# Two passes over the tokens instead of one, with the token choice run between the products for keys and values

**Profiler page.** How to read it: one execution, slowest core, us unless ns; L and a number is a source line. 1 busy time by engine, 2 the same in 40 slices (tenths; PEclk the granted TensorE clock), 3 DMA queues, 4 the chain that set the end, 5 groups by cost and what they waited for, 6 DMA issues and landing times. The chain is left out here.

```text
span 3532.8 us, 51268 instructions
## 1 busy us (share of the span) xinstructions
PE 3195.4 (90%) x16656; PEld 1485.3 (42%) x16656; DVE 2696.1 (76%) x3990; ACT 1032.0 (29%) x1454; POOL 1512.4 (43%) x1311
## 2 busy tenths in 40 slices
PE   5999999025999999999959999999999999999998
PEld 1555544011333333333324555555555555555554
DVE  4677775894666666666628899898998999989985
ACT  1333323001666666666621111111111111111111
POOL 0323332003555555555424444444444444444442
PEclk8999999556999999999979999999999999999999
DMA  5566564301322222232220101000001000010100
GB/s 191 170 202 179 189 200 146 115 0 47 84 79 79 79 79 79 79 82 81 73 82 24 31 30 33 30 27 33 30 30 33 27 33 30 30 33 27 33 21 15
DMA packets 194397, 252.71 MB, mean 72 GB/s; under 512 B 58580, under 2 KB 114260, under 8 KB 193492
## 3 DMA queue, kind: packets, MB, share of 16 engines
q1 hardware_dynamic: 177944, 245.07, 22.6%
q0 software_dynamic: 16384, 6.76, 1.0%
HBM read 154.68 MB, written 97.04 MB: 71 GB/s over the span
## 5 line engine op out<-in xcount | busy, mean ns | idle before, releaser
L1049 DVE TENSOR_REDUCE top<-ps_max 128x1 f32<-128x1024 f32 x384 | 463.3, 1222 | 232.3 <-PE ps_max L1194 229.4
L1137 ACT ACTIVATE p<-ps_exp,p_bias 128x820 f32<-128x820 f32 x512 | 482.9, 943 | 368.0 <-PE ps_exp L1232 362.4
L1243 PE MATMUL ps_out<-p,v_tok 128*33 128x410 f32 x2048 | 403.6, 515 | 0.0
L1013 POOL DMA_INDIRECT o_d<-o_rows,chosen x256 | 248.9, 972 | 342.9 <-DVE o_rows L1084 273.5
L1674 ACT ACTIVATE silu<-f_g 128x512 f32<-128x512 f32 (+1 forms) x192 | 107.8, 562 | 799.5 <-PE f_u L1743 799.5
L1232 PE MATMUL ps_exp<-q_exp,k_exp 98*128 98x410 f16 x1024 | 268.2, 344 | 43.6 <-ACT p L1137 43.6
L1743 PE MATMUL f_g<-gu,xT_lo 128*128 128x512 f16 (+1 forms) x768 | 278.7, 363 | 0.0
L1741 PE MATMUL f_g<-gu,xT_hi 128*128 128x512 f16 (+1 forms) x768 | 278.6, 363 | 0.0
L1742 PE MATMUL f_g<-gu,xT_hi 128*128 128x512 f16 (+1 forms) x768 | 278.5, 363 | 0.0
L994 POOL DMA_INDIRECT q_sel<-q_d,chosen x256 | 243.9, 953 | 79.6 <-issue 62.6
L1741 PE MATMUL f_u<-gu,xT_hi 128*128 128x512 f16 (+1 forms) x768 | 277.9, 362 | 0.0
(11 more groups left out here) (211 smaller groups left out, 6452.2 us busy)
## 6 DMA issues: line engine op xcount, KB each, us to landing
k_max<-k_d SPq DMA_DIRECT2D x192, 128.0 KB, 2.9
k_exp<-k_d SPq DMA_DIRECT2D x192, 128.0 KB, 2.5
v_d<-v SPq DMA_DIRECT2D x16, 1056.0 KB, 7.4
v_tok<-v_d SPq DMA_DIRECT2D x64, 264.0 KB
x<-in_x SPq DMA_DIRECT2D x16, 1024.0 KB, 6.2
q_d<-q SPq DMA_DIRECT2D x16, 1024.0 KB, 6.0
o_d<-zeros SPq DMA_DIRECT2D x16, 1024.0 KB, 8.1
a_in<-o_d SPq DMA_DIRECT2D x64, 256.0 KB, 2.6
```

The costliest lines, as they stand in the source:

```text
L1013: pool.indirect_dma_start(o_rows, bass.IndirectOffsetOnAxis(ap=con["chosen"][0:n, t, h:h + 1], axis=0), o_rows_of[u][0:n, t, :], None).the ...
L1049: ve.tensor_reduce(top[:, t, half:half + 1], ps[:, :, :].rearrange("p a n -> p (a n)"), AX.X, ALU.max, negate=True).then_inc(max_done, 1)
L1137: act.activation(p32[k % PB][:, :, :], ps_exp[:, :, 0:NQ], ACT.Exp, bias=con["p_bias"][:, 0:1], scale=scale).then_inc(p_done, 1)
L1243: last = pe.matmul(ps_out[at:at + VCOLS, 0:NQ], v_tok[u][:, t, :], p32[k % PB][:, s, :], start=k == 0, stop=k == STEPS - 1)
```

**Starting point.**

| what | value |
|---|---|
| time, median of 3 runs | 3537.55 us (3536.14 to 3539.56) |
| time of the profiled execution | 3534.74 us |
| its span | 3532.8 us |
| TensorE busy | 3195.4 us, 90% |
| VectorE busy | 2696.1 us, 76% |
| ScalarE busy | 1032.0 us, 29% |
| GpSimd busy | 1512.4 us, 43% |
| TensorE, first 10 of 40 slices (tenths busy) | 5999999025 |
| granted clock, first 10 slices (tenths) | 8999999556 |

**Reference program.**

```python
mod = (_silu(L0_c) @ L0_wmod).reshape(L0_c.shape[0], 6, 1, -1)
sa, ca, ga, sb, cb, gb = (mod[:, 0], mod[:, 1], mod[:, 2], mod[:, 3], mod[:, 4], mod[:, 5])
h = _layernorm(x, axis=-1) * (1 + ca) + sa
Q, K, V = proj(Wq, bq), proj(Wk, bk), proj(Wv, bv)        # per head: BH = 64, L = 2048, hd = 32
query_norms = jnp.linalg.norm(Q, axis=2)
_, top_idx = jax.lax.top_k(query_norms, top_u)            # top_u = 409
scores = jnp.einsum('bud,bld->bul', Q_sel, K) * scale
out_sel = jnp.einsum('bul,bld->bud', softmax(scores), V)
out_full = out_full.at[jnp.arange(BH)[:, None], top_idx].set(out_sel)   # zeros elsewhere
x = x + ga * (out @ Wo.T + bo)
h = _layernorm(x, axis=-1) * (1 + cb) + sb
h = jax.nn.silu(fp4_linear(h, w_gate)) * fp4_linear(h, w_up)
x = x + gb * fp4_linear(h, w_down)
```

**Modification.**

`prepare` and `project` become `queries`, a first pass over the 16 blocks that makes only the first two of six modulation vectors, the normalised tokens, the queries and their norms, and stores the tokens' high and low parts to memory. The centring moves from VectorE to ScalarE, as a scale and a shift that GpSimd works out in four operations where it had two; the squares move to ScalarE too. Tokens have three buffers. `keys_values` is a second pass over the same tokens, first the two blocks still on the chip and then the stored ones. Between its products stand the other four modulation vectors, the 31 rounds of the choice (on 128 rows of 1024 norms, the halves added by a small TensorE product), the ranks, the lists and the weight units, one unit in the first slot and two in each later one from the ninth on, with two buffers. `attend` now loads the feed-forward weights, in its slots 3 to 8, and zeroes the output of each batch while it works on the one before. Semaphores of the early part are cleared behind a barrier.

```diff
+    def clear_sems(self):
+
+        self.nc.clear_and_free_semaphores(self.used)
+        self.nc.all_engine_barrier()
...
+def queries(nc, keep, io, scratch, con, proj, h_hi, h_lo):
+    BLOCKS = B * L // N
+    PER_B = L // N
+    PROJ_IN = {2: 1, 6: 2, 9: 3}
+    PROJ_AT = {5: 1, 8: 2, 11: 3}
...
+                def load(n):
+                    need(sp, h_turned, (n - 2) * KC)
+                    sp.dma_start(xt[n % 3][:, :, :], x_blocks[n]).then_inc(x_loaded[n % 3], 16)
...
+                for n in range(BLOCKS):
+                    if n < BLOCKS - 2:
+                        spill(n)
+                    if n + 3 < BLOCKS:
+                        load(n + 3)
+                    if n in PROJ_IN:
+                        load_weights(PROJ_IN[n])
+                    if n >= 2:
...
+                def inverse_deviation(n):
+                    need(pool, xhat_done, n)
+                    pool.wait_ge(mv_done, n + 1)
+                    pool.tensor_scalar(rstd[:, :], mv[:, :, 1], EPS, None, ALU.add).then_inc(var_eps, 1)
+                    pool.wait_ge(var_eps, n * 3 + 1)
+                    pool.tensor_tensor(rstd[:, :], rstd[:, :], half[:, :], ALU.pow).then_inc(var_eps, 1)
+                    pool.wait_ge(var_eps, n * 3 + 2)
+                    pool.tensor_tensor(shift[:, :], mv[:, :, 0], rstd[:, :], ALU.mult).then_inc(var_eps, 1)
+                    pool.wait_ge(var_eps, n * 3 + 3)
+                    pool.tensor_scalar(shift[:, :], shift[:, :], -1.0, None, ALU.mult).then_inc(rstd_done, 1)
+
+                def low_of_h(n):
+                    for k in range(2):
+                        half_of = slice(k * KC // 2, (k + 1) * KC // 2)
+                        pool.wait_ge(hhi_done, n * 2 + k + 1)
+                        pool.tensor_tensor(h_lo[n % 2][:, half_of, :], h32[:, half_of, :], h_hi[n % 2][:, half_of, :],
+                                           ALU.subtract).then_inc(hlo_done, 1)
+
+                inverse_deviation(0)
+                inverse_deviation(1)
+                low_of_h(0)
+                for n in range(BLOCKS):
+                    if n + 2 < BLOCKS:
+                        inverse_deviation(n + 2)
+                    if n + 1 < BLOCKS:
+                        low_of_h(n + 1)
...
+                for n in range(BLOCKS):
+                    if n + 2 < BLOCKS:
+                        moments(n + 2)
+                    take_queries(n, 0)
+                    if n in PROJ_AT:
+                        low_of_weights(PROJ_AT[n])
+                    take_queries(n, 1)
+                    if n >= 1:
+                        norms(n - 1)
+                    take_queries(n, 2)
+                    take_queries(n, 3)
...
+                def center(n):
+                    act.wait_ge(rstd_done, n + 1)
+                    for t in range(TB):
+                        last = act.activation(xt[n % 3][:, t, :], xt[n % 3][:, t, :], ACT.Identity, bias=shift[:, t:t + 1],
+                                              scale=rstd[:, t:t + 1])
+                    last.then_inc(xhat_done, 1)
+
...
+                act.wait_ge(c_loaded, 16)
+                act.activation(con["c_silu"][:, :, :], cT[:, :, :], ACT.Silu).then_inc(c_silu, 1)
+                center(0)
+                high_of_weights(0)
+                center(1)
+                act.wait_ge(modT_done, 1)
+                modulate(0, range(KC))
+                for n in range(BLOCKS):
+                    if n + 1 < BLOCKS:
+                        modulate(n + 1, range(0, 2))
+                    if n >= 1:
+                        square(n - 1)
+                    if n + 1 < BLOCKS:
+                        modulate(n + 1, range(2, KC))
+                    if n + 2 < BLOCKS:
+                        center(n + 2)
+                    if n >= 2:
+                        take_norms(n - 2)
+                    if n in PROJ_AT:
+                        high_of_weights(PROJ_AT[n])
+                square(BLOCKS - 1)
+                for n in (BLOCKS - 2, BLOCKS - 1):
+                    take_norms(n)
 
...
+                pe.wait_ge(proj_lo, 1)
+                for n in range(BLOCKS):
+                    if n + 1 < BLOCKS:
+                        turn(n + 1, range(0, 2))
+                    query(n, 0)
+                    if n + 1 < BLOCKS:
+                        turn(n + 1, range(2, KC))
+                    query(n, 1)
+                    if n >= 2:
+                        turn_norms(n - 2)
...
+def keys_values(nc, keep, io, scratch, con, proj, h_hi, h_lo):
+    BLOCKS = B * L // N
+    PER_B = L // N
+    ORDER = [BLOCKS - 2, BLOCKS - 1] + list(range(BLOCKS - 2))
     BITS = 31
...
+    CHOOSE = GROUPS
+    MODS_AT = {GROUPS + 1: 2, GROUPS + 3: 3, 2 * GROUPS + 1: 4, 2 * GROUPS + 3: 5}
+    RANK = 5 * GROUPS
+    MARK = 6 * GROUPS + 1
+    SUM = MARK + 2
+    LIST = 8 * GROUPS + 3
+    GATE_UNITS = FF // P
+    UNITS = GATE_UNITS + B
+    F_STEPS = 7
...
+                def load_h(s):
+                    sp.wait_ge(v_ready, (s - 1) * TB)
+                    for part, t in ((0, h_hi[s % 2]), (1, h_lo[s % 2])):
+                        sp.dma_start(t[:, :, :], scratch["h"][part, ORDER[s]]).then_inc(h_in[s % 2], 16)
...
+                for s in range(BLOCKS):
+                    next_unit(s, 0)
+                    done_unit(s, 0)
+                    if s == 7:
+                        load_unit(1)
+                    next_unit(s, KC)
+                    if 8 <= s < 8 + PER_B:
+                        sp.dma_start(o_blocks[s - 8], zeros[:, :].unsqueeze(1).to_broadcast([P, TB, D]))\
+                          .then_inc(con["o_zeroed"], 16)
+                    store_keys(s)
+                    if s == 3:
+                        sp.wait_ge(mod2_done, 4)
+                        sp.dma_start(scratch["mod"][:, 2:6, :], mods[:, :, :]).then_inc(mod_stored, 16)
+                    if s * GROUPS < SUM + PARTS <= (s + 1) * GROUPS:
+                        sp.wait_ge(taken, PARTS)
+                        for h in range(QH):
+                            sp.dma_start(list_blocks[h], blocks_of[h:HIGH * QH:QH, :, h, :]).then_inc(list_moved, 16)
+                        sp.wait_ge(list_moved, 16 * QH)
+                        sp.dma_start(lists[:, :], scratch["list"]).then_inc(list_in, 16)
+                    done_unit(s, KC)
+                    if s + 2 < BLOCKS:
+                        load_h(s + 2)
+                    store_values(s)
+                sp.wait_ge(k_stored, 32 * BLOCKS)
...
+                def count_trial(k):
+                    if k == 0:
+                        ve.wait_ge(nrm_loaded, 32)
+                    ve.wait_ge(settled, k + 1)
+                    ve.tensor_scalar(trial[:, :], best[:, :], 1 << (BITS - 1 - k), None, ALU.bitwise_or).then_inc(tried, 1)
+                    ve.wait_ge(tried, k + 1)
+                    ve.tensor_scalar(a[:, :], nrm[:, :], trial[:, :].bitcast(F32), None, ALU.is_ge, ALU.add,
+                                     accum_out=count[:, :]).then_inc(counted, 1)
+
+                def keep_trial(k):
+                    ve.wait_ge(summed_up, k + 1)
+                    ve.tensor_scalar(enough[:, :], c_ps[:, 0:1], float(TOP), None, ALU.is_ge).then_inc(pick_step, 1)
+                    ve.wait_ge(pick_step, k + 1)
...
+                def mark(p):
+                    q, s = divmod(p, 2)
+                    need(ve, summed, p - 1)
+                    if s == 0:
+                        for c in range(HIGH):
+                            ve.scalar_tensor_tensor(out=row_at[q % 2][:, :, c, :], in0=high[:, q, :, :], scalar=float(c),
+                                                    in1=row[:, :, :], op0=ALU.is_equal, op1=ALU.mult)
+                    for c in range(HALF):
+                        made = ve.tensor_scalar(low_at[p % 2][:, c, :, :], low[:, q, :, :], float(s * HALF + c), None, ALU.is_equal)
...
+                for s in range(BLOCKS):
+                    for g in range(GROUPS):
+                        at = s * GROUPS + g
+                        k = at - CHOOSE
+                        if 0 <= k < BITS:
+                            count_trial(k)
+                        if unit_at(s, g) is not None:
+                            for step in (2 * (g % KC), 2 * (g % KC) + 1):
+                                quantise(unit_at(s, g), step)
+                        if g % KC and last_unit(s, g) is not None:
+                            low_of_unit(last_unit(s, g), g % KC - 1)
+                        if at - 1 in MODS_AT:
+                            take_mod(MODS_AT[at - 1])
+                        if g > KC:
+                            take_values(s, g - KC - 1)
+                        if 0 <= at - RANK < GROUPS:
+                            rank(at - RANK)
+                        if at == MARK - 1:
+                            codes()
+                        if 0 <= at - MARK < PARTS:
+                            mark(at - MARK)
```

(228 more changed lines are left out.)

931 lines of the change are left out of this document (409 added, 522 removed).

**After the run.** Run time went down by 3.5%.

The changed kernel takes 3414.1 us (median of 4 runs, 3412.47 to 3417.03) against 3536.85 us before: a ratio of 0.9653 with a 95% interval of 0.9637 to 0.967, 122.7 us less. The forecast was 3418 us, with a range of 3375 to 3465 us. The profile of the changed kernel is of its slowest run, 3417.03 us: its second pass takes 445.2 us, where three later runs with the same second pass took 441.3, 441.8 and 442.2 us.

The account below looks back on a forecast made before the run. TensorE was taken to set the pace while tokens are projected. An earlier start (32 us) and the vanished choice and lists (207 us) save 239 us, 119 us come back: 3537.5 - 239 + 119 = 3418 us, range 3375 to 3465 us.

Parts of the forecast that it names:

- The choice and the lists leave the path: Between last value and first gather: 207 us with TensorE almost idle vanish; last stores, semaphore clearing and barrier return 8 us.
- The earlier start: Kernel start: early token loads and only two modulation vectors before the queries start the first projection near 34 us, 32 sooner.
- The cost in the projection: Both projection passes: list sums, modulation products, waits, drain, GpSimd's pace, single buffers and token reloads add 111 us.
- first pass over its 200 us of TensorE work: First pass: GpSimd's operations behind VectorE's moments make a block near 13.5 us, not 12.5; 16 us more.
- between the passes: Drain between the two passes, with the last norms turned and stored: 12 us.
- second pass, choice left aside, over the other 347.75 us: Second pass: single key and value buffers and the reloads of the tokens may add 10 us.
- choice, lists and modulation between the products: Second pass: list sums 32.9 us, 32 of 48 modulation products about 15 us, VectorE ranking, conversion and marks 25 us waits.
- The step that failed upward: First pass: four small GpSimd operations of about 1.04 us and two of 2.41 us per block; 16 us more in all.
- The step that failed downward: Projection: single key and value buffers and token reloads may add 10 us.
- The strongest way to the other side: Paired passes wait on GpSimd's chain and saturated DMA, 8 us in each of 32 slots: 3648 us; chance of slower 0.05.

**Why the prediction came out right, and which of its terms were mis-sized.**

**The choice and the lists leave the path: foreseen as 207 us out and 8 us back, 199 us net; measured 204.0 us net.** This is the main cause of the measured 122.7 us. Before, TensorE was busy for 35.4 of the 212.4 us from 614.0 us to 826.4 us, while VectorE counted, ranked and marked. After, only 8.4 us lie between the last value product and attention. With the choice put back in front of the second pass's products, all else kept, the kernel took 3542.1 us, 128.0 us more than the changed kernel's 3414.1 us and no faster than the kernel before. The choice still lasts 196 us when it runs alone, in its new layout of 128 rows; between the products it costs 66.6 us (445.2 against 378.6 us for the second pass), or 63 us by the 441.3 to 442.2 us of the later runs.

The forecast was 5 us short here because it took the four products in the stretch from 820 to 830 us of the kernel before for attention's first. They are the transposes of the lists; attention's first product comes at 838.30 us:

```profile
825.07 0.53 PE L842 MATMUL l_turn<-ident,l_lists 64*128 64x64 f16 x4 [17.24 <-DMA l_lists<-list_d]
...
826.40 0.35 POOL L986 MEMSET q_sel<- 128x128 f32 x2 [72.89 <-POOLq L791]
...
838.30 0.71 PE L1180 MATMUL ps_misc<-ident,q_split 128*96 128x128 f16 x4 [12.70 <-POOL q_split L1005]
```

The new layout of 128 rows also cut a counting operation from 2.34 to 1.28 us on VectorE, which the forecast did not name. What that alone is worth was not tried.

**The earlier start: foreseen as 32 us, measured 30.8 us.** The first query product moves from 66.25 to 35.44 us. With 8 MB of loads put ahead of the tokens again it moved to 66.1 us and the time rose by 26.7 us, so most of this term reaches the end.

**The cost in the projection: foreseen as 111 us, measured 112.6 us, with errors that cancel.**

| term | foreseen us | measured us |
|---|---|---|
| first pass over its 200 us of TensorE work | 16 | 5.5 |
| between the passes | 12 | 9.7 |
| second pass, choice left aside, over the other 347.75 us | 10 | 30.8 |
| choice, lists and modulation between the products | 72.9 | 66.6 |
| sum | 110.9 | 112.6 |

The 347.75 us are what the 547.75 us of before leave after the first pass's 200 us; the 378.6 us come from the run with the choice put back in front of the second pass's products. In the last term the forecast had 47.9 us of products and 25 us of waits. Measured were 53.2 us of longer TensorE busy time (413.1 against 359.8 us) and 13.3 us of added idle time, so the waits were put too high.

The step that failed upward is the first pass's, where GpSimd's chain behind VectorE's moments was to set a pace of 13.5 us a block. Four small GpSimd operations were each priced at 1.04 us, the mean of the power, and the rest take 0.20 to 0.38 us. The first pass ran at 12.84 us a block, and TensorE set its pace: it was busy for 200.5 of 205.5 us, GpSimd for 86.8 us.

The step that failed downward is "single key and value buffers and the reloads of the tokens may add 10 us". The cost is 30.8 us, and the run with the choice put back in front shows its two parts, as TensorE is busy for 359.8 of the 378.6 us. The larger part is idle time: TensorE waits 18.8 us for weight units that GpSimd scales (21.2 us in the changed kernel). Two units a slot are quantised by VectorE up to the very group in which TensorE wants to transpose them, with GpSimd's 1.93 us between. The prediction did not name this wait.

Part of it begins with weight rows that land late. In the changed kernel three gate and up units whose rows kept VectorE waiting for 18.26, 3.19 and 2.90 us made TensorE wait 4.09, 3.06 and 3.07 us. With a megabyte of zeroing per slot moved out of four of the slots concerned, the rows landed no sooner and the wait was 21.3 us, so the zeroing is not the cause. The late rows share their queue with a store: from 480 to 720 us, gate rows loaded into that buffer right behind the 1 MB store of the values took a median of 9.2 us to land, and those loaded into the other buffer 4.2 us. Two units of the down weights account for another 4.71 and 5.17 us; their chain is longer, and when the choice stood alone one of them made TensorE wait 4.18 us without late rows. No run loaded the rows earlier or in another order, so how the 21.2 us divide between the loads and the chain stays open.

The other 12.1 us are longer busy time, 359.8 us for work that took 347.75 us in the kernel before. They go with the granted clock, which stays at 1.00 while TensorE does not wait and falls to 0.50 behind a wait. From the same run, with the choice in front:

```profile
500.00:600.00 100.00, 100.00 (x465) 45.30 (x463) 13.84 (x20) 22.60 (x24) 20.35 (x5) 1.00 0.54 154
...
742.50:748.00 5.50, 5.43 (x15) 2.51 (x16) 5.36 (x7) 0.60 (x1) 0.02 (x1) 0.50 1.05 285
```

The second stretch begins where a wait of 3.07 us for a weight unit ends.

**The strongest way to the other side did not happen.** It asked for 8 us of waits in each of 32 slots. The first pass keeps TensorE busy for 200.5 of 205.5 us, and the second for 413.1 of 445.2 us.

**Left out of the sum.** Attention loads the feed-forward weights now and zeroes three batches. From its first instruction to the end of the profile it is 2710.9 us against 2706.4 us before. The five other runs with this attention had 2708.6 to 2709.1 us, so it costs some 2 to 4 us. What of this belongs to the loads was not separated.

**What to carry to other kernels.**

A stretch that one engine fills while TensorE idles is worth its length less what its TensorE part and its waits cost between other products; here 196 us alone became 66.6 us interleaved, and the second pass over the tokens, which the interleaving needs, cost about 46 us by itself (the 5.5, 9.7 and 30.8 us of the table). Check that trade before splitting a loop. Where a chain of three engines hands a unit on just as it is wanted, look for a wait at each hand-over even when every engine is below its limit, and follow it back to the load at its head. Add the lower clock that can follow such a wait: here 0.50 for 5.5 us behind a wait of 3.07 us. Price small operations one by one.

**What the runs showed of the hardware.**

**A cheap VectorE operation waited out a GpSimd operation.** From the timeline of the kernel after (start and duration in us):

```profile
527.00 4.07 POOL L674 TENSOR_TENSOR k_lo<-k,k_hi 128x2048 f16<-128x2048 f32 x1 [2.02 <-ACT k_hi L903]
528.55 0.68 DVE L724 SCALAR_TENSOR_TENSOR v<-mm,bv 128x512 f32<-128x512 f32 x1
529.15 2.47 DVE L702 TENSOR_SCALAR f_magic<-f_src 128x1024 int32<-128x1024 int32 x1
531.66 0.69 DVE L704 TENSOR_SCALAR f_magic<-f_magic 128x1024 f32<-128x1024 f32 x1
```

The masking of a unit's exponents takes 0.68 us where GpSimd rests, and 2.47 us here: it ends at 531.62 us, 0.55 us after GpSimd's subtraction at 531.07 us. Its neighbour at 528.55 us ran at its usual 0.68 us under the same subtraction; it reads one of its inputs from PSUM. A smaller operation, the unit's scale, takes 0.20 us elsewhere and 3.70 us here; it ends at 553.73 us, GpSimd's subtraction at 553.69 us:

```profile
549.62 4.07 POOL L674 TENSOR_TENSOR k_lo<-k,k_hi 128x2048 f16<-128x2048 f32 x1 [2.02 <-ACT k_hi L903]
550.03 3.70 DVE L695 TENSOR_SCALAR f_scale<-f_amax 128x64 f32<-128x64 f32 x1
```

The groups by form show the sum of it:

```profile
L702 DVE TENSOR_SCALAR f_magic<-f_src 128x1024 int32<-128x1024 int32 x6 | 11.4, 1894 | 0.0
...
L695 DVE TENSOR_SCALAR f_scale<-f_amax 128x64 f32<-128x64 f32 x11 | 9.5, 859 | 1.3 <-POOL f_quant L667 1.0
...
L702 DVE TENSOR_SCALAR f_magic<-t_spare 128x1024 int32<-128x1024 int32 x5 | 3.4, 686 | 0.0
```

The same mask averages 1894 ns on the units of one buffer, where three of six fall beside a GpSimd subtraction (4.13, 2.47 and 2.71 us) and three take 0.68 us, and 686 ns on those of the other, whose turn falls beside no GpSimd work: 6 x (1.894 - 0.686) = 7.2 us more of VectorE time. The profile counts all of this as busy time, not as a wait. The Trainium skill, page "SBUF — State Buffer", section "SBUF: two separate sides", calls the port pair that the two engines share an exclusive lock, "not a bandwidth split". The trace agrees: the mask and the scale ended just after GpSimd did.

**TensorE's clock after the break between the passes.** TensorE's last work before the second pass was a transpose of norms, 1.02 us at 246.49 us between two waits of 4.6 and 3.1 us. The first product of the pass came at 250.57 us. Those up to about 255 us started 0.43 us apart and the following ones 0.22 us apart: the granted clock's two levels of 1.2 and 2.4 GHz, which the view by stretch shows as 0.50 and 1.00.

```profile
250.57:255.00 4.43, 4.43 (x11) 1.64 (x12) 1.73 (x7) 0.00 (x0) 0.46 (x5) 0.50 0.68 152
256.00:262.00 6.00, 6.00 (x29) 2.73 (x28) 3.19 (x4) 1.90 (x3) 0.00 (x0) 1.00 1.02 383
```

The stretch between the passes has a mean granted clock of 0.72, and the lone choice, where TensorE was busy 76 of 196 us, 0.64. The Trainium skill, page "TensorE: Matmul & The Clock Gate", section "What's actually happening", has the same two levels for an idle and a busy array, and the trace agrees with it.
